# A new interleaved order for the streams of an attention and channel-mix kernel on eight cores

## The diff under test

The one stream of keys, which held the loads, the queries' steps and the keys' steps, is split into three: loads (`l`), keys (`k`) and queries (`q`). The loads come in another sequence (chunk 0 ahead of the weights, `wv` ahead of chunk 2). In the keys' stream chunk `j + 2` is normalized between the turning and the projection of chunk `j`. The string that interleaves the streams is new throughout: chunks 0 and 1 are projected ahead of the queries, the first scores come earlier in the list, and the last projections of keys and values come later in it, in the fifth and sixth lines of the string. The steps themselves are the same.

```diff
-    keys = [("w_load", "wk"), ("x_load", 0), ("w_load", "wq"), ("xqp_load",), ("x_load", 1), ("x_load", 2), ("x_load", 3)]
-    keys += rows("q", 0) + [("w_load", "wv"), ("x_load", 4)] + rows(1)
-    keys += [("wstat", "wk"), ("wscale", "wk")] + normal(0) + [("wturn", "wk"), ("wstat", "wq"), ("beta",)]
-    keys += normal("q") + [("wscale", "wq"), ("wturn", "wq")] + turned(0) + normal(1) + turned("q") + projected("q") + projected(0)
-    keys += rows(2) + normal(2) + turned(1) + normal(3) + projected(1)
...
-    keys += turned(6) + projected(6) + turned(7) + projected(7)
+    loads = [("x_load", 0), ("w_load", "wk"), ("w_load", "wq"), ("xqp_load",), ("x_load", 1), ("w_load", "wv"), ("x_load", 2)]
+    loads += rows("q", 0) + [("x_load", 3)] + rows(1)
+    for j in range(4, NT):
+        loads += [("x_load", j)] + rows(j - 2)
+    loads += rows(NT - 2, NT - 1)
+    keys = normal(0) + [("wstat", "wk"), ("wscale", "wk"), ("wturn", "wk")] + normal(1)
+    for j in range(NT):
+        keys += turned(j) + (normal(j + 2) if j + 2 < NT else []) + projected(j)
+    queries = [("wstat", "wq"), ("beta",)] + normal("q") + [("wscale", "wq"), ("wturn", "wq")] + turned("q") + projected("q")
...
-    return {"k": keys, "v": values, "m": maxima, "s": scores, "p": sums, "f": tokens}
+    return {"l": loads, "k": keys, "q": queries, "v": values, "m": maxima, "s": scores, "p": sums, "f": tokens}
...
-    "kkkkkkkkkkkkkkkkkkkkkkkkkkkkkkkvkkvkkkkkkkkkkkkkkvkkkvkvvkvkkkvkvkmkkvkkkmvvmmmkkkkvkmkkvkkvmmmkvkvv",
-    "mkmkmkkkkmmmmmmvmmkkvvkvmkkvmmmmmmkkkkmmmmkkkmvmkmmmkvmmkmmmmvkkkkmmmmmmmkvvvmmmmvmmvmmmkkvvmvfmmsvv",
...
-    "sssppfsffspsfsfpsspsspssspsspspppffffffffffff",
+    "llllkkllkllklqklkkllvkkkkqkklvqkklqkkqkkqkkkvkkqkkvkqkkqkvqqqqvvlvqkkkvlkkkkvmmlklmmkmmkkvkmmvmlklvm",
+    "mkmmmkmmvmvkkmmmmkkkkvmkkmmmvmmmmkvmmmkkkkvmmmmmmkmmvmmskmskvsmsmmmvsmmvsmmmvppkmmmspmmspmsmppsmmvmkm",
...
+    "msmmpmsmfpfmmsspsmvmpmmpmsfmmmmpmmsfmmssmmpmmsmsmpmmsfssmmpmmfsfssmmpmmpmsmvfmpmmkmsmmmfpmmsmsmpmmsm",
...
+    "ssppspsfspspsspfsspsfspsspssffpppffffffffffff",
```

More of the change, by code:

```diff
@@ L148, in rows @@
         return [("rows_load", which) for which in parts]
-    keys = [("w_load", "wk"), ("x_load", 0), ("w_load", "wq"), ("xqp_load",), ("x_load", 1), ("x_load", 2), ("x_load", 3)]
-    keys += rows("q", 0) + [("w_load", "wv"), ("x_load", 4)] + rows(1)
-    keys += [("wstat", "wk"), ("wscale", "wk")] + normal(0) + [("wturn", "wk"), ("wstat", "wq"), ("beta",)]
-    keys += normal("q") + [("wscale", "wq"), ("wturn", "wq")] + turned(0) + normal(1) + turned("q") + projected("q") + projected(0)
-    keys += rows(2) + normal(2) + turned(1) + normal(3) + projected(1)
-    keys += [("x_load", 5)] + rows(3) + turned(2) + normal(4) + projected(2) + [("x_load", 6)] + rows(4)
-    keys += turned(3) + normal(5) + projected(3) + [("x_load", 7)] + normal(6) + rows(5)
-    keys += turned(4) + projected(4) + rows(6) + normal(7) + turned(5) + projected(5) + rows(7)
-    keys += turned(6) + projected(6) + turned(7) + projected(7)
+    loads = [("x_load", 0), ("w_load", "wk"), ("w_load", "wq"), ("xqp_load",), ("x_load", 1), ("w_load", "wv"), ("x_load", 2)]
[7 more added lines that the diff above has]
+    queries = [("wstat", "wq"), ("beta",)] + normal("q") + [("wscale", "wq"), ("wturn", "wq")] + turned("q") + projected("q")
     values = [("wstat", "wv"), ("wscale", "wv"), ("wturn", "wv")]
@@ L183, in make_streams @@
         tokens += [(kind, t) for kind in ("mix", "up", "gate", "down", "out")]
-    return {"k": keys, "v": values, "m": maxima, "s": scores, "p": sums, "f": tokens}
+    return {"l": loads, "k": keys, "q": queries, "v": values, "m": maxima, "s": scores, "p": sums, "f": tokens}
 ORDER = (
-    "kkkkkkkkkkkkkkkkkkkkkkkkkkkkkkkvkkvkkkkkkkkkkkkkkvkkkvkvvkvkkkvkvkmkkvkkkmvvmmmkkkkvkmkkvkkvmmmkvkvv",
-    "mkmkmkkkkmmmmmmvmmkkvvkvmkkvmmmmmmkkkkmmmmkkkmvmkmmmkvmmkmmmmvkkkkmmmmmmmkvvvmmmmvmmvmmmkkvvmvfmmsvv",
[L190 to L195, removed]
-    "sssppfsffspsfsfpsspsspssspsspspppffffffffffff",
+    "llllkkllkllklqklkkllvkkkkqkklvqkklqkkqkkqkkkvkkqkkvkqkkqkvqqqqvvlvqkkkvlkkkkvmmlklmmkmmkkvkmmvmlklvm",
+    "mkmmmkmmvmvkkmmmkkkkvmkkmmmvmmmmkvmmmkkkkvmmmmmmkmmvmmskmskvsmsmmmvsmmvsmmmvppkmmmspmmspmsmppsmmvmkm",
+    "mlmsmsmmpsmmkmsmmpsmsmppmsmmpsmmmspkmkssmmmppfpmmfvpmsmsmfmvfmmvmsmmsvmpmfmmfpfmmmmsvfsmmsvmmssmmpmm",
+    "pmffpfpmmfmsmfmmffvmmmsmmsfsmmpmsmmsvmvmsmmpmmssmmpsmmvmpsmmvsmmmpvmmmmmmpmsmfsmsmmfpmmsfmfspmsmfpvs",
+    "msmmpmsmfpfmmsspsmvmpmmpmsfmmmmpmmsfmmssmmpmmsmsmpmmsfssmmpmmfsfssmmpmmpmsmvmfpmmkmsmmmfpmmsmsmpmmsm",
+    "smpmmsfsmmpmmvmsmsmvmsmmsppmfpmmmmfsvmssmmmpmfffsmsmpmsmmsmpmssmmpmmssmmsmpmsmmspmmpsmsmpmmsfmmsmpmm",
+    "mmsmpmsmmpmmsfmmfssmmpmmssmmppmsmmpmsmmsmpmsmmsmpmsmmsmpfmmfsmmmmsmmsmpmsmmpmmsmpmsmffmsmmppsmmsfmsm",
+    "msmpmmssmmpmmssmmpmmspmfsmmmmsfpmmsmsmpmsmmssmmsmpmmssmpmpsmmsmpmsmmsmpmsmmsmpmsmmsmpfmfmfspmsfspsmf",
+    "ssppspsfspspsspfsspsfspsspssffpppffffffffffff",
 )
```

## What the kernel has to compute

```python
x = L0_attn_x                                   # (1, 4096, 256)
n = layernorm(x)
q, k, v = n @ wq.T, n @ wk.T, n @ wv.T          # 16 heads of 16
scores = where(causal, q k^T / 4, -10000)
x = x + (softmax(scores) @ v) @ wo.T
n = layernorm(x); prev = n shifted by one token
xk, xr = mu_k * n + (1 - mu_k) * prev, mu_r * n + (1 - mu_r) * prev
x = x + sigmoid(xr @ W_r.T) * (square(relu(xk @ W_k.T)) @ W_v.T)
```

## Where the time went without the edit

| | before |
|---|---|
| time, median of 3 runs | 377.26 us (376.91 to 385.26) |
| profiled execution's own time | 378.0 us |
| span of its slowest core (core 0) | 376.3 us |
| spans of the eight cores | 371.7 to 376.3 us |
| mean granted TensorE clock, core 0 | 0.936 |
| DMA traffic of the core | 17.74 MB |

### Profiler output for the unedited kernel

How to read it: one execution, slowest core, us unless ns; L and a number is a source line. 1 busy time by engine, 2 the same in 40 slices (tenths; PEclk the granted TensorE clock), 3 DMA queues, 4 the chain that set the end, 5 groups by cost and what they waited for, 6 DMA issues and landing times.

```text
span 376.3 us, 15314 instructions; the slowest of 8 cores (371.7 to 376.3 us)
## 1 busy us (share of the span) xinstructions
PE 317.8 (84%) x6692; PEld 216.0 (57%) x6692; DVE 248.8 (66%) x536; ACT 215.1 (57%) x315; POOL 74.2 (20%) x217
## 2 busy tenths in 40 slices
PE   1299699999999998998988988898888997979745
PEld 0255456655566766767565656565555675657524
DVE  3837257887775757787867968587789697841021
ACT  1144234343366876787874768564585785867821
POOL 4636616532022111111020010101001001010000
PEclk9999789999999999999998989589899699998976
DMA  6919989656641000000000000000000000000000
GB/s 179 266 63 137 135 151 162 144 92 103 145 98 23 3 6 4 20 14 6 17 4 2 18 4 3 4 3 3 16 3 4 2 6 2 3 4 16 3 2 14
DMA packets 10273, 17.74 MB, mean 47 GB/s; under 512 B 2410, under 2 KB 5434, under 8 KB 10186
## 3 DMA queue, kind: packets, MB, share of 16 engines
q1 hardware_dynamic: 9040, 14.23, 18.7%
q0 software_dynamic: 1024, 2.47, 4.3%
q10 hardware_dynamic: 144, 0.07, 0.1%
HBM read 9.02 MB, written 0.53 MB: 25 GB/s over the span
## 4 chain that ended last, share of the span: by engine, by line
PE 62%; issue 10%; DVE 8%; ACT 7%; DMA 5%; POOL 3%; SPq 2%; POOLq 0%; ACTq 0%; DVEq 0%
PE ctx_ps L1084 16%; PE banks L1009 12%; PE banks L1050 9%; PE banks L972 8%; PE banks L991 7%; ACT probs L707 6%; DVE row_max L845 6%; PE banks L1121 5%; DMA keys<-halves 3%; SPq L540 2%; DMA queries<-max_turned 2%; PE banks L1138 1%; DMA early<-core_wk 1%; PE banks L958 1%; PE banks L929 1%
## 5 line engine op out<-in xcount | busy, mean ns | idle before, releaser
L845 DVE TENSOR_REDUCE row_max<-banks 128x1 f32<-128x512 f32 x288 | 181.4, 683 | 47.7 <-PE banks L1009 39.2
L707 ACT ACTIVATE probs<-banks,pow_out 128x1008 f32<-128x1008 f32 (+3 forms) x164 | 162.4, 1034 | 49.4 <-PE banks L1050 47.2
L1009 PE MATMUL banks<-keys,queries 59*64 59x512 f16 (+3 forms) x704 | 92.7, 374 | 10.4 <-DVE row_max L845 3.6
L1084 PE MATMUL ctx_ps<-probs,values 128*32 128x126 f32 (+1 forms) x2656 | 86.8, 272 | 3.2 <-issue 2.5
L1050 PE MATMUL banks<-queries,keys 59*64 59x126 f16 (+1 forms) x2656 | 74.6, 224 | 12.4 <-ACT probs L707 7.1
L1084 PEld LDWEIGHTS ctx_ps<-probs,values 128*32 128x32 f32 x2656 | 66.1, 113 | 17.1 <-issue 12.3
L1050 PEld LDWEIGHTS banks<-queries,keys 59*64 59x64 f16 x2656 | 55.3, 112 | 29.3 <-issue 19.9
L646 POOL TENSOR_SCALAR_AFFINE_SELECT probs<-probs 62x126 f32<-62x126 f32 x64 | 18.7, 293 | 197.9 <-ACT probs L707 197.5
L1009 PEld LDWEIGHTS banks<-keys,queries 59*64 59x64 f16 x704 | 30.1, 108 | 40.5 <-DVE row_max L845 16.2
L991 PE MATMUL banks<-wvT,shared 128*128 128x256 f32 x128 | 33.5, 398 | 0.3 <-DVE row_max L843 0.3
L972 PE MATMUL banks<-shared,wkT 128*128 128x512 f32 x64 | 30.9, 627 | 0.9 <-DVE row_max L845 0.5
(11 more groups left out here) (114 smaller groups left out, 226.6 us busy)
## 6 DMA issues: line engine op xcount, KB each, us to landing
values<-core_x SPq DMA_DIRECT2D x8, 512.0 KB, 12.6
keys<-halves SPq DMA_DIRECT2D x32, 128.0 KB, 6.0
keys<-halves POOLq DMA_DIRECT2D x16, 128.0 KB, 5.8
keys<-core_key_rows SPq DMA_DIRECT2D x16, 88.0 KB
queries<-max_turned SPq DMA_DIRECT2D x64, 0.5 KB
shared<-core_xqp SPq DMA_DIRECT2D x1, 640.0 KB, 10.9
queries<-ctx_sb SPq DMA_DIRECT2D x4, 144.0 KB, 5.4
shared<-core_xq SPq DMA_DIRECT2D x4, 126.0 KB
```

Source lines behind the costliest of these rows:

```text
L707: nc.scalar.activation(probs[:, s % PSLOTS, :, 0:w], scores[:, 2 * (s % 2):2 * (s % 2) + 2, 0:w], ACT.Exp, scale=pow_out[:, 5:6]).then_inc ...
L845: nc.vector.reduce_max(row_max[:, slot, e, n, c:c + 1], bank, AXX).then_inc(max_done, 1)
L1009: last = nc.tensor.matmul(bank[head_rows(x, 64), at:at + w], queries_of(g, x, e, slice(RS * r, RS * (r + 1))), keys_of(g, x, e, T * c, w), ...
L1084: last = nc.tensor.matmul(ctx_ps[32 * i:32 * i + 32, first:TQ], values[:, v0:v0 + 32], probs[:, slots[x], e, at:at + TQ - first], start=(k ...
```

## Forecast, written ahead of the run

The prediction took TensorE, busy 317.8 us of a 376.3 us span, to bound the kernel. It took 377 less 5, 3 and 4 as about 366 us and said 367 us, range 357 to 377.

## On the chip

Change in run time: -7.1%.

| | before | after |
|---|---|---|
| median | 378.85 us (4 runs, 376.91 to 385.26) | 350.59 us (4 runs, 349.19 to 354.42) |
| span of the slowest core | 376.3 us | 347.5 us |
| mean granted clock, that core | 0.936 | 0.974 |

The ratio of the times is 0.9286, with a 95% interval of 0.9177 to 0.9395: 7.1% faster.

A forecast was written before the change was run, and what follows sets the result against it.

The forecast's parts named there:

- TensorE bounds the kernel, and only its idle time and the clock can be won: Whole kernel: TensorE, busy 317.8 of 376.3 us, sets the time; winnable is part of 58.5 us idle, and the clock.
- 5 us in the first twenty and 3 around 45: Start of the kernel: chunk 0 turned and projected first gives TensorE work from about 12 us, saving 5 and 3 us.
- 4 us for the gaps behind 50 us: Behind 50 us: sooner scores and kept-back projections of keys and values fill part of 38 us of gaps, saving 4 us.
- For a better clock elsewhere I count nothing: Rest of the kernel: no gain was counted for a better granted clock beyond the terms of the sum.
- The feared way to the other side: Late queries and in-order waits of POOL and SP stall the scores: about 383 us; slower by over 2%, chance 0.08.

## Review

### Why the prediction was right in direction and wrong in size

The prediction was faster, 367 us with a range of 357 to 377 and a chance of 0.57 for a gain over 2%. The kernel became faster by 7.1%, about 27 us, where about 10 were forecast, and its 350.6 us lie below the range. (The terms of the sum, 377 less 5, 3 and 4, give 365 and not the 366 that it states; the slip changes nothing here.)

**Main cause.** The whole gain lies behind 150 us, where the new order takes 197.5 us and the old one 226.3: TensorE stands for 18.1 us there in place of 34.3, and its clock is 0.97 in place of 0.91. About 18 of the 27 us come from the borders between units (a unit is a query range and a group of heads). A unit's scores need its row maxima turned and placed among the queries; that takes some 4 us, and the old list left too little work between the placing and the first score. TensorE's waits at these borders are short, 8.0 us in all, but its clock falls to the half at four of them, for 23.8 us. With the old list untouched, and only the waits for the turning and the placing taken away from query range 1 on, these four falls were gone and the kernel took 360.6 and 363.4 us against about 380. That shows what the borders cost in the old list. With the old order up to the first score of the sixth unit and the new order behind it, the kernel took 362.0 us, and the wait for the placing was gone. The two ways agree on the size. That the second, and with it the new order, gains by the same mechanism as the first is read from the waits (4.6 us for the placing to none, 3.4 us for the POOL work ahead of the turning to 1.5, and to 0.3 in the new order) and from the clock, which has no fall between 150 us and the tail in the new order; no run separates it from other merits of the new spacing there, such as fewer waits for ACT.

**"TensorE bounds the kernel, and only its idle time and the clock can be won": right.** The same 6692 matmuls took 305.9 us of busy time in place of 317.8, and idle time fell from 58.5 to 41.6 us.

**"5 us in the first twenty and 3 around 45": wrong, but not what made the time too high.** The front was read as slack because TensorE stood idle there. In the first 60 us it stood for 19.2 us before and for 18.3 after. The idle time only changed its cause: one wait of 14.1 us for the scaled weights in place of two that sum to 13.0 (the work that was to begin at about 12 us began at 14.1), and again 3.2 us, for the placing of the queries. TensorE's first scores for a row maximum began at 47.8 us in place of 43.2. What the front did win is the clock between 40 and 50 us, 1.00 in place of 0.66, and with it a lead of some 5 us in work done by 60 us (an estimate that weighs each matmul by the mean time of its kind at the full clock). By 150 us the lead is gone: between 90 and 100 us the new order waits 2.2 us and has a clock of 0.69, and over the first 150 us both kernels have TensorE busy for 126 us at a clock of 0.98. The new front with the old order behind it took 385.3 us, 1.8% longer than before. So of the forecast 8 us nothing was left.

**"4 us for the gaps behind 50 us": the step that failed; the right place, far too small.** Behind 150 us alone the idle time fell by 16.2 us. TensorE's waits from 60 us on for ACT's probs, the placing of the maxima, the row maxima and POOL's max_parts sum to 18.7 us before (7.1, 4.6, 3.6 and 3.4) and to 3.6 us after (2.3, none, 1.0 and 0.3). The prediction had named only those for ACT's probs, and took earlier scores and late projections to be what fills the gaps. With all projections as early as before and the new order otherwise, the kernel lost its gain in the first half (376.7 us), yet the stretch from 200 us on still ran at clocks of 0.97 and 1.00, without a projection left. So late projections are not what makes that stretch fast; the order of maxima, scores and sums does it without them.

**"For a better clock elsewhere I count nothing": the other step that failed, a term put at nothing.** From 200 to 300 us the granted clock rose from 0.87 to 1.00, and over the whole run TensorE's busy time fell by 11.9 us with the same 6692 matmuls. In the old trace TensorE waited 0.27, 0.20 and 0.55 us at one border, and the clock was then at 0.50 for some 6 us in which TensorE was busy throughout. Taking away 8.0 us of direct waits gave 17 to 19 us, so the waits at the borders cost somewhat more than twice their length. The Trainium skill, page "Perfetto Trace Analysis", section "Optimization Strategy", advises to find the gaps on the engine one optimizes for and to make what they wait for start sooner. That agrees with these runs, but the length of the gaps was less than half of what they cost.

**The feared way to the other side: not here, but real.** The prediction feared that POOL and SP, working through one list, would stall the scores. In the new order they do not. In the four lists made by moving steps the waits for POOL grew: with the maxima moved earlier in the old order the kernel took 399.7 us and waited 8.1 us for POOL's max_parts; with the projections moved early in the new order it took 376.7 us and waited 8.3 us for it; with the maxima moved later in the new order it took 375.2 us in one execution and waited 6.5 us for it in another; with the new front ahead of the old order it took 385.3 us and waited 6.7 us.

**What stays open.** Some 9 us of the gain are not explained by the borders: the new order behind an old first part gained 4.8%, the new order as a whole 7.1%. The first scores come at 76 us in the new order and at 103 in that mixed list, with fewer projections kept back. Since the new order and the old one are level in work done at 150 us, the first part seems to matter by what it leaves for later, not by time won in it; no run shows this. Putting the projections early loses everything, but brings new waits at the borders with it, so the price of keeping them back is not known. Nor was the new order run with the border waits taken away.

### What to carry to other kernels

Where one list drives all engines, look for the round trips that one piece of work makes through several engines and a transfer (here 4.0 us from the turning of a unit's maxima to its first score), and count the independent steps that the list leaves behind each of them; here a short wait, repeated, cost its length and the slower clock behind it. To price such a wait, take away what is waited for and leave the list as it is: moving steps changes the neighbours of all the others, and four such tests mixed the cause with new waits. Idle time at the start is not by itself a gain to be had: here it only changed its cause, and the first result that others wait for came 4.6 us later.

### What was not expected of the hardware

Short waits of TensorE had a large echo in its clock. In the old order waits of 0.27, 0.20 and 0.55 us, within 3 us, stood ahead of a fall from 1.00 to 0.50 at 291 us, and the clock stayed there up to about 298 us while TensorE was busy. A wait of 1.3 us for the POOL work at another border stood ahead of 10 us at 0.50, from 236.7 us on. The old order from 200 to 300 us, with such borders in it, had a mean of 0.87; the new order, without them, 1.00; the old order with its border waits taken away from query range 1 on, 0.93 and 0.97 in the two halves of that stretch, and 1.00 from 207.7 to 258.9 us.
